# Pooled output: the sums of the activations become the stationary operand, and the search runs half a projection later

### What is the reference?

```python
def step(carry, _):
    xc, active, history, done = carry
    h = jax.nn.relu(jnp.einsum('btc,fc->btf', xc, Wm) * active[:, None, :])
    x_new = jnp.einsum('btf,cf->btc', h, Wp)
    pooled = x_new.mean(axis=1)
    ck = jnp.einsum('bd,fd->bf', jax.nn.relu(jnp.einsum('bc,dc->bd', pooled, Wc1)), Wc2)
    new_mask = _topk_mask(ck, ITER_SIZE)                    # the 1024 largest of 3072
    combined = jnp.clip(history + new_mask, 0.0, 1.0)
    novelty = (combined - history).sum(axis=1).mean() / ITER_SIZE
    done_next = jnp.logical_or(done, novelty < R)           # R = 0.7
    ...
# x: (2, 1024, 256), three steps, 3072 hidden features of which the first 1024 are active in step 1
x = x + jnp.tanh(g_ffn[0]) * x_fin
```

### What was edited?

`pooled_sums` multiplied a 128 x 128 block of raw Wp (stationary, fp32) by the four columns of `hs` (moving), for each of 8 features blocks and 2 halves of the output, and left the pooled output with its features on the partitions. Now VectorE cuts the sums into a high and a low fp32r half (`hs_cut`), in two groups of four blocks. TensorE holds the 8 columns of a block as the stationary operand and moves the 256 columns of Wp's high half and then of its low half, 16 matmuls in all, in two groups: one after the last hidden tile, one between the halves of projection 9. VectorE copies the 8 x 256 result out, two transposes turn it, and VectorE sums it. The small product with Wc1 and all that follows it stand later in TensorE's order: the product between the halves of projection 10, the candidates after it, the first count between the halves of projection 13, the last small product after projection 15.

```diff
+        top[0] += FT * CH * 2 * 4
+        hs_cut = place("hs_cut", [P, FT, B, 2, CPB], F32R, o_rows + 2 * P * P * 4 // P)
@@ VectorE
+            def split_sums(j0, j1):
+                dve.wait_ge(h_hi, 3 * FT + j1)
+                src = hs[:, j0:j1, :].rearrange("p j (b c) -> p j b c", b=B)
+                dve.tensor_copy(hs_cut[:, j0:j1, :, 0, :], src).then_inc(hs_split, 1)
+                dve.wait_ge(hs_split, j1 // 2 - 1)
+                dve.tensor_tensor(hs_cut[:, j0:j1, :, 1, :], src, hs_cut[:, j0:j1, :, 0, :].bitcast(F32),
+                                  ALU.subtract).then_inc(hs_split, 1)
             for j in range(FT):
                 hidden_low(3 * FT + j)
+                if j % 4 == 3:
+                    split_sums(j - 3, j + 1)
             dve.wait_ge(search_pe, 1)
-            dve.tensor_reduce(plT[:, :, :], ps[:, BC[0]:BC[0] + DK, 0:CH].rearrange("p k (b c) -> p k b c", b=B), AX.X,
+            dve.tensor_copy(z[0:2 * CH, 0, :], ps[0:2 * CH, BC[0], 0:D]).then_inc(search_dve, 1)
+            dve.wait_ge(sums_turned, 1)
+            dve.tensor_reduce(plT[:, :, :], ps[:, BC[1], 0:DK * 2 * CH].rearrange("p (k b c) -> p k b c", k=DK, b=B), AX.X,
                               ALU.add).then_inc(search_dve, 1)
@@ TensorE
-            def pooled_sums(j):
-                pe.wait_ge(h_hi, 3 * FT + j + 1)
+            def pooled_sums(j0, j1):
+                pe.wait_ge(hs_split, 2 * (j1 // 4))
+                for j in range(j0, j1):
+                    w = hs_cut[:, j, :, :, :].rearrange("p b a c -> p (b a c)")
+                    pe.matmul(ps[0:2 * CH, BC[0], 0:D], w, Wph[:, j, :], start=j == 0, stop=False)
+                    mm = pe.matmul(ps[0:2 * CH, BC[0], 0:D], w, Wpl[:, j, :], start=False, stop=j == FT - 1)
+                if j1 == FT:
+                    mm.then_inc(search_pe, 1)
+            def turn_sums():
+                pe.wait_ge(search_dve, 1)
                 for k in range(DK):
-                    mm = pe.matmul(ps[:, BC[k], 0:CH], wp_raw[:, j, P * k:P * k + P], hs[:, j, :],
-                                   start=j == 0, stop=j == FT - 1)
-                if j == FT - 1:
-                    mm.then_inc(search_pe, 1)
+                    mm = pe.transpose(ps[:, BC[1], 2 * CH * k:2 * CH * k + 2 * CH], z[0:2 * CH, 0, P * k:P * k + P],
+                                      ident[0:2 * CH, 0:2 * CH])
+                mm.then_inc(sums_turned, 1)
             for j in range(FT):
                 hidden_tile(3 * FT + j)
-                if j >= 2:
-                    pooled_sums(j - 2)
+            pooled_sums(0, FT // 2)
             project(9, (0,))
-            pooled_sums(FT - 2)
-            pooled_sums(FT - 1)
+            pooled_sums(FT // 2, FT)
             project(9, (1,))
-            pe.wait_ge(search_dve, 1)
+            turn_sums()
+            project(10, (0,))
+            pe.wait_ge(search_dve, 2)
             pe.wait_ge(wc_in, 16 * 4)
             for k in range(DK):
                 mm = pe.matmul(ps[:, BC[1], 0:B], w_c1[:, k, :], plT[:, k, :], start=k == 0, stop=k == DK - 1)
             mm.then_inc(search_pe, 1)
-            project(10, (0,))
+            project(10, (1,))
             candidates()
-            project(10, (1,))
             project(11)
             project(12)
+            project(13, (0,))
             count(0)
-            project(13)
+            project(13, (1,))
             project(14)
             count(1)
-            project(15, (0,))
-            pe.wait_ge(search_dve, 6)
+            project(15)
+            pe.wait_ge(search_dve, 7)
             pe.matmul(ps[0:1, BC[1], 0:2], onec[:, :], srch[:, 8:10], start=True, stop=True).then_inc(search_pe, 1)
-            project(15, (1,))
```

More of the change, by code:

```diff
@@ L331, in flamingo_block @@
             sem, ("search_pe", "search_dve", "ck_copied", "flag_ready", "wc_cut"))
+        hs_split, sums_turned = sem("hs_split"), sem("sums_turned")
         g_w, g_h, g_relu, g_y, g_add, g_small, g_pe, g_copy, g_iota, g_out, g_sum, g_z, g_turn = map(
@@ L1411, in _ @@
             dve.tensor_copy(r_hi[:, :].rearrange("p (b h) -> p b h", b=B), r_wide).then_inc(search_dve, 1)
-            dve.wait_ge(search_dve, 2)
+            dve.wait_ge(search_dve, 3)
             dve.tensor_tensor(r_lo[:, :].rearrange("p (b h) -> p b h", b=B), r_wide,
@@ L1800, in _ @@
             project(8)
-            def pooled_sums(j):
-                pe.wait_ge(h_hi, 3 * FT + j + 1)
+            def pooled_sums(j0, j1):
[8 more added lines that the diff above has]
+                pe.wait_ge(search_dve, 1)
                 for k in range(DK):
-                    mm = pe.matmul(ps[:, BC[k], 0:CH], wp_raw[:, j, P * k:P * k + P], hs[:, j, :],
-                                   start=j == 0, stop=j == FT - 1)
-                if j == FT - 1:
-                    mm.then_inc(search_pe, 1)
+                    mm = pe.transpose(ps[:, BC[1], 2 * CH * k:2 * CH * k + 2 * CH], z[0:2 * CH, 0, P * k:P * k + P],
+                                      ident[0:2 * CH, 0:2 * CH])
+                mm.then_inc(sums_turned, 1)
             def candidates():
-                pe.wait_ge(search_dve, 3)
+                pe.wait_ge(search_dve, 4)
                 pe.wait_ge(wc_cut, 3)
@@ L1821, in count @@
             def count(n):
-                pe.wait_ge(search_dve, 4 + n)
+                pe.wait_ge(search_dve, 5 + n)
                 pe.wait_ge(ck_copied, 3)
```

### Where does the old version spend its time?

The page is one execution under the profiler, slowest core; times in us unless marked ns, Lnnn a source line. Parts: engine busy times, 40 slices in busy tenths (PEclk is TensorE's granted clock), DMA queues, the critical chain, the costliest instruction groups (busy, mean ns, idle before and its releaser), DMA issues.

```text
span 331.9 us, 5047 instructions
## 1 busy us (share of the span) xinstructions
PE 321.3 (97%) x1886; PEld 284.8 (86%) x1886; DVE 224.2 (68%) x511; ACT 164.5 (50%) x339; POOL 121.2 (37%) x122
## 2 busy tenths in 40 slices
PE   7889999999899999999999999999999999999995
PEld 6278898789789888989888889998889998889994
DVE  4389986456676878887778865568576675543680
ACT  3489864475354465464665544235455425542411
POOL 4353011006314632966244752350531522830121
PEclk9999999999999999999999999999999999999998
DMA  3993000070000000000000000000000019100011
GB/s 108 395 342 111 1 2 0 0 253 1 0 2 0 1 2 0 3 1 0 2 0 3 0 0 2 0 2 0 0 3 1 2 47 235 35 0 2 0 65 67
DMA packets 10275, 14.02 MB, mean 42 GB/s; under 512 B 1259, under 2 KB 8841, under 8 KB 10121
## 3 DMA queue, kind: packets, MB, share of 16 engines
q1 hardware_dynamic: 9889, 13.66, 12.7%
q10 hardware_dynamic: 296, 0.01, 0.0%
q0 software_dynamic: 64, 0.01, 0.0%
HBM read 11.58 MB, written 2.10 MB: 41 GB/s over the span
## 4 chain that ended last, share of the span: by engine, by line
PE 83%; DVE 10%; DMA 2%; ACT 2%; SPq 1%; issue 1%; POOL 0%; POOLq 0%; DVEq 0%; ACTq 0%
PE ps L1453 18%; PE ps L1455 17%; PE ps L1454 17%; PE ps L1616 10%; PE ps L1618 5%; PE ps L1638 5%; PE ps L1587 3%; DMA Wkv_s<-in_L_xattn_Wkv_dram 2%; PE ps L1569 2%; PE ps L1524 2%; DVE small L1090 1%; PE ps L1653 1%; DVE small L1113 1%; DVE kn L1226 1%; DVE Wql L1274 1%; PE ps L1473 1%
## 5 line engine op out<-in xcount | busy, mean ns | idle before, releaser
L567 POOL TENSOR_TENSOR E<-E,small 128x1248 f32<-128x1248 f32 x16 | 36.4, 2275 | 83.8 <-DVE small L1150 83.8
L1616 PE MATMUL ps<-VW,ph 128*128 128x512 f32 x160 | 58.7, 403 | 0.0
L830 ACT ACTIVATE ph<-ps 128x512 fp32r<-128x512 f32 (+1 forms) x48 | 23.5, 526 | 60.8 <-PE ps L1638 60.8
L1618 PE MATMUL ps<-VW,pl 128*128 128x256 f32 x160 | 44.9, 281 | 0.0
L1192 DVE TENSOR_TENSOR pl<-ps,ph 128x512 fp32r<-128x512 f32 (+1 forms) x48 | 27.4, 599 | 20.6 <-ACT ph L830 20.6
L1616 PEld LDWEIGHTS ps<-VW,ph 128*128 128x128 f32 x160 | 30.1, 188 | 6.9 <-issue 0.2
L1453 PE MATMUL ps<-Ah,xnh 128*128 128x390 f32 (+1 forms) x96 | 33.9, 353 | 0.0
L1454 PE MATMUL ps<-Al,xnh 128*128 128x390 f32 (+1 forms) x96 | 33.8, 352 | 0.0
L1455 PE MATMUL ps<-Ah,xnl 128*128 128x390 f32 (+1 forms) x96 | 33.8, 352 | 0.0
L1141 DVE TENSOR_TENSOR E<-ps,small 128x390 f32<-128x390 f32 (+1 forms) x48 | 27.2, 587 | 7.2 <-PE ps L1455 6.4
L561 POOL TENSOR_TENSOR xnl<-xf,xnh 128x512 fp32r<-128x512 f32 x8 | 11.2, 1394 | 54.8 <-ACT xnh L766 54.8
(11 more groups left out here) (204 smaller groups left out, 793.9 us busy)
## 6 DMA issues: line engine op xcount, KB each, us to landing
resid<-in_x_dram SPq DMA_DIRECT2D x4, 512.0 KB, 7.4
w_c<-in_L_ffn_Wc_dram SPq DMA_DIRECT2D x2, 768.0 KB, 7.6
out_dram<-yo SPq DMA_DIRECT2D x3, 512.0 KB, 7.9
Wkv_s<-in_L_xattn_Wkv_dram SPq DMA_DIRECT2D x2, 512.0 KB, 6.7
wq_raw<-in_L_xattn_Wq_dram SPq DMA_DIRECT2D x1, 1024.0 KB, 9.7
Wkv_s<-in_L_xattn_Wkv_dram SPq DMA_DIRECT2D x1, 1024.0 KB, 11.6
wqT<-in_L_xattn_WqT_dram SPq DMA_DIRECT2D x1, 1024.0 KB, 14.2
Wo_s<-in_L_xattn_Wo_dram SPq DMA_DIRECT2D x1, 1024.0 KB, 16.2
```

Source lines behind the costliest of these rows:

```text
L567: pool.tensor_tensor(E[:, t % 2, 0:PACK].rearrange("p (h j) -> p h j", h=HEADS), E[:, t % 2, 0:PACK].rearrange("p (h j) -> p h j", h=HEADS ...
L830: act.activation(ph[:, k0:k1, :], ps[:, BT[n % 2], 0:P * (k1 - k0)].rearrange("p (m t) -> p m t", t=P), ACT.Copy).then_inc(p_hi, 1)
L1616: pe.matmul(ps[:, BV, :], ph[:, m, :], VW[b][:, m, :, :].rearrange("p a c -> p (a c)"), start=m == 0, stop=False)
L1618: mm = pe.matmul(ps[:, BV, 0:D], pl[:, m, :], VWh[b][:, m, :], start=False, stop=m == KT - 1)
```

### What were the times without the change?

| | before |
|---|---|
| median of 3 runs | 333.03 us |
| profiled execution, its own time | 333.65 us |
| span of the profile | 331.9 us |
| TensorE busy | 321.3 us (97%) |
| VectorE busy | 224.2 us (68%) |
| ScalarE busy | 164.5 us (50%) |
| GpSimd busy | 121.2 us (37%) |
| granted TensorE clock, mean | 0.997 |

### What did the forecast say?

TensorE was taken to set the pace. The sums' saving going into a wait (0), the second wait (+0.45) and the moved last product (-0.3) gave about +0.1 us: 333.1 us, between 332.6 and 333.6.

### What happened to the run time?

Slower: a run takes 0.55% more time than it did.

| | before | after |
|---|---|---|
| median | 333.16 us (6 runs, 333.02 to 333.81) | 335.06 us (6 runs, 334.80 to 335.36) |
| span of the profiled execution | 331.9 us | 333.1 us |
| TensorE busy | 321.3 us | 319.7 us |

The ratio is 1.0055, with a 95% interval of 1.0045 to 1.0065: the change makes the kernel slower, by about 1.8 us (1.9 us between the medians).

What follows compares the result with a forecast made beforehand.

Steps and rivals of the forecast that it cites:

- The cheaper sums: Pooled sums on TensorE: old interruptions of hidden tiles about 3.6 us, new sums 1.9 plus turn 0.3, saving 1.4 us.
- The saving turns into a wait: TensorE before projection 11: waits about 1.65 us for ScalarE to empty tile 9's bank, starting at 312.48 us as before.
- A second wait at the second count: TensorE at the second count: arrives at 324.2 us, VectorE's indicator is ready at 324.65, a new wait of 0.45 us.
- The end follows the last projection: Kernel end: last copy, addition and store simply follow; moving the last small product gives 0.2 us, switching some 0.1.
- The way to a slower kernel that the prediction named: Turn and sums on TensorE cost 0.7 us more, delaying everything behind the candidates: about 333.9 us; chance of slower 0.09.

### Why was the prediction wrong?

Forecast were 333.1 us and no change; measured were 335.06 us against 333.16, a ratio of 1.0055.

**The cheaper sums: right.** The small fp32 products that interrupted the hidden tiles cost about 3.6 us; 16 fp32r matmuls at 0.12 us and a turn were to take their place, a saving of about 1.4 us. The sums do step at 0.12 us and cost 1.83 us, their turn costs 0.4 us with the slower matmul behind it where 0.3 was forecast, together 2.2 us as forecast, and the hidden tiles run through without a break.

**The saving turns into a wait: right.** Since the search stands half a projection later in the order, the candidates start at 308.00 us (308.02 before), and projection 11 must wait for tile 9's bank, which ScalarE empties behind its three copies of the candidates. It starts at 312.46 us (312.48 before). Of the delay of 1.7 us, where 1.65 was forecast, the profile shows 1.55 us as idle. With tile 9 scaled ahead of those copies projection 11 starts at 310.76 us, and the kernel's ratio falls from 1.0055 to 1.0009, some 1.5 us.

**A second wait at the second count: right.** Forecast were 0.45 us; the count starts 0.47 us later than TensorE could have started it, of which the profile shows 0.31 us as idle. ScalarE takes up the last tile 0.25 us later than before where 0.1 was forecast. With nothing branching on the flag, the changed kernel takes 0.53 us more than the kernel before treated alike (333.65 and 333.12 us): that much at most is the share of TensorE's order.

**The end follows the last projection: wrong, and this step is the miss.** The prediction held that the last copy, addition and store simply follow the last projection, and booked the move of the last small product behind projection 15 as 0.2 us saved. TensorE did gain by that move: with it alone made in the kernel before, ScalarE takes up the last tile 0.2 us earlier. But the product feeds the flag on which all engines branch over the general path (the code for further steps, not entered for these inputs), and no term stood for that. The flag came at 328.66 us instead of 326.67. The branches of VectorE and TensorE are followed by the fetch of a 16 KB and an 8 KB packet of instructions. Before, these packets started at 329.36 and 328.7 us, ahead of the last store's packets; after, both started at 330.3 us, together with them, and the store landed in 3.2 us instead of 2.2. That is the main cause of the slowdown: with only this product put back between the halves of projection 15, the changed kernel takes 333.87 us and its ratio falls from 1.0055 to 1.0016, though both waits of TensorE remain. And with only this product moved in the kernel before, it takes 334.74 us (ratio 1.0037), though TensorE is done 0.2 us earlier.

It is not the lateness of the flag by itself. With the flag as late and waited for, but no read, no branch, no code and no fetch behind it, the store lands in 1.7 us and the changed kernel takes 333.65 us, 1.0003 of the kernel before. That the store's delay comes from the fetch, and not from the reads or branches, is shown in two ways. With the product put back, all reads and branches are there, only the fetch lies 1.6 us ahead of the store, and the store lands in 1.7 us. And in the changed kernel the 16 KB packet lasts until 331.6 us, when the store's last nine packets, a sixteenth of its 144, begin to start. How much of the slowdown the end of VectorE would have kept had only the store been quicker was not tried: VectorE gets past its branch at 332.3 us, 3.0 us after it, and SyncE past the store at 332.7.

The Trainium skill, Runtime: NRT & Kernel Launch, section Instruction fetch mechanics, says that instructions are fetched through DMA in blocks of 16 KiB and that a "taken branch whose target isn't in the current 2-page window forces a DMA fetch of the target page". By that rule the 16 KB packet should appear where the branch is taken and vanish without it. The traces agree on both: behind VectorE's branch there is one such packet, and without the branch and the code behind it there is none, 15 in the whole trace instead of 16. The 8 KB packets of the traces are half such a block.

**The way to a slower kernel that the prediction named** was a dearer turn and dearer sums, some 0.7 us, for a time of 333.9 us. It did not come about: the sums and the turn together cost the 2.2 us that were forecast. The range ended at 333.6 us since no term in it stood for the flag.

### What carries over to other kernels?

A small product that feeds a flag may be off TensorE's critical path and still set the end: follow the flag to the branches behind it and see what they fetch, and when. Keep a runtime branch so early that its fetch is over before the last store starts; here moving one product of 0.19 us decided 1.2 to 1.6 us, in three pairs of kernels that differ in nothing else. And a saving in front of a fixed order of copies comes out only if the copy that the next matmul needs stands first: tile 9 first and the flag's product early, together, made the kernel 0.39% faster than before (332.18 us), where the change as written made it 0.55% slower.

### What was not expected of the hardware?

A single large packet can hold up the end of a store. The last store has 128 KB in 144 packets, 16 of them under 512 bytes. In the changed kernel 127 of them started in one microsecond, and the remaining 17 trickled over the next ones, eight before 331.5 us and nine from 331.6 us on, as the 16 KB of instructions ended. In both other kernels with a slow store the last nine packets also start within 0.03 us of the end of the 16 KB packet: from 331.53 us with only the flag's product moved in the kernel before, and from 330.45 us with the change and tile 9 scaled first. This is read as one DMA engine working off its sixteenth of the store behind the instructions; the views don't name the engine of a packet. The store's landing took 1.7 us in both kernels with no fetch near it, 2.2 us with the 16 KB packet starting 0.7 us ahead of its packets, and 3.2 to 3.7 us with it in their midst. With the fetch some 1.6 us ahead it took 1.7 us (the flag's product put back, flag at 327.41 us) and 1.9 us (that and tile 9 first).

The read of the flag and the branch were not quick either. In the kernel before, VectorE's read of the flag takes 0.99 us, its branch stands at 327.7 us, and the 16 KB packet starts only at 329.36 us. In the changed kernel the read takes 0.55 us, the branch stands at 329.3 us and the packet starts at 330.35 us.
